# A recurrent stage with weights loaded ahead, small clearing pieces, ScalarE normalizing, and TensorE's step in another order

## The chip, the cores and the metric

One Trainium2 chip, all 8 cores. Each core computes one of 8 sequences of 2048 tokens with 1024 features, without exchange between cores. The time is device microseconds of the slowest core. Engines: PE is TensorE, DVE VectorE, ACT ScalarE, POOL GpSimd, SP SyncE, whose queue issues transfers (as does GpSimd's).

## The reference, cut to what matters

Two layers, each `x = x + s * silu(g)`. The change lies in the first layer's recurrence and the layer norm behind it:

```python
z = causal_conv4(xn @ W_in) + b_conv          # 2 x 1024 features and 32 scores
x_val, x_gate = z[..., :D], silu(z[..., D:2*D])
p_w = exp(clip(score)) * time_w                # per head and position
poly = w0 + w1*x5 - w2*x5**2
merged = [p_w*poly*cos(x5*theta), p_w*poly*sin(x5*theta), p_w]
cs = cumsum(merged, axis=1)                    # over 2048 positions
re, im = num_re/den, num_im/den
rsq = rsqrt(mean(re**2 + im**2) + 1e-5)        # per head and position
y = (re*rsq) @ W_re + (im*rsq) @ W_im;  s = (y * x_gate) @ W_out
x = x + s * silu(ffn(xn));  xn = layernorm(x)
```

Layer 1 behind it (window attention, full attention, a routed mixture of 8 experts) is not changed, but its experts' weights are converted and its token buffer is cleared during the recurrence.

## The kernel before

Every engine runs its own hand-written list; order is set by that list and by semaphores alone. The stages are the front (norm, quantized product), the recurrence (`rec_*`, lines 715 to 1395), projections with the experts, and the two attentions. Stage ends are barriers of four engines; SyncE waits for the first two of them.

The recurrence has 16 items (`it`: 8 groups of 128 features, twice, for two halves of 1024 positions) of 4 steps each (`m`, one theta each), so 64 steps `s`. In step s each engine does:
- **ScalarE** (`rec_scalar`): `sincos(s+1)` writes `trig` (line 1147); then, where there is one, `z_in` copies the z product of the step before out of PSUM into `zr` (line 1112), or `conv_out` copies a convolution into `xv` (1122) or `gate` (1124); `squares(s-1)` (1160); `angle(s+2)` (1136); in every fourth step `slope` (1153).
- **VectorE** (`rec_vector`): `values(s)` (1251), sums of four, a scan and two adds that end `cs` (last instruction at line 1285), `angle(s+2)` (1239); in every fourth step `finish_y` (1296) takes a y tile out of PSUM, and in another `poly` (1229, 1230) prepares the next item with `pwx`.
- **TensorE** (`rec_tensor`): in this order a z product (`project_z`, line 972, steps 3 and 0 of four), a convolution (`project_conv`, 985, steps 1 and 2), the contraction of step s-1 (`contract`: 1047 sums the squares of heads and waits for `sq`, 1057 forms y from `cs`), then half an output tile (1068).
- **GpSimd** carries the scan's end and loads `wz` and pieces of expert weights; **SyncE** (`rec_sync`) clears `xs` (line 895), loads `pwx` (392), writes back expert pieces (903), stores the norms `rn` in HBM (`keep_norm`, 908) and reads them back spread over 128 partitions as `rnx` (`load_norm`, 916), and moves tiles of x.

`scale_of` (1165, 1168) turns a batch's sums into `rn`; `scale_y` (1304) applies `rnx` to y. From step 39 on (`OUT0`), six output tiles run inside the loop: TensorE's halves in positions q = 0 and 1 of four, VectorE's `times_gate` (1313), `residual` (1320), `moments` (1324 to 1327) and `normalize` (1332), ScalarE's `sums` (1175, 1177) and `inv_std` (1182, 1184). Ten more tiles follow the loop. SyncE transposes each normalized tile into `xn_fm` (886), which the router's product (1507) reads.

## Time and profile before

| | |
|---|---|
| median of 3 runs | 1890.09 us (1817.66, 1890.09, 1890.43) |
| profiled execution | 1814.69 us, its span 1813.1 us |
| spans of the 8 cores | 1802.6 to 1813.1 us |
| busy in the span | PE 72%, DVE 64%, ACT 62%, POOL 10% |
| recurrence, from its first instruction to the barrier | 261.6 to about 853 us |

The page cuts the span in 40 slices of 45.3 us; a digit is the busy share in tenths (9 is 90% or more), PEclk the granted TensorE clock in tenths of full speed, DMA the busy share of the transfer engines. The recurrence is the 6th to the 19th digit:

```profile
PE   0047766177776886656999988878888888877884
DVE  8788774498997987876688622267344444426764
ACT  1378245299898997964344322255477777787881
PEclk9997888598897887868999999955899999989997
DMA  8364239554455446249454489823211111031333
```

### The profile page before, as it was taken

To read this page: it belongs to the slowest core of one execution; us is meant where nothing else is said; L and a number is where in the kernel's file an instruction comes from. 1 tells how busy PE (TensorE), PEld (TensorE's weight loads), DVE (VectorE), ACT (ScalarE), POOL (GpSimd) and SP (SyncE) were. 2 spreads that over 40 slices of the span, in tenths; PEclk is the share of its full clock that TensorE was granted. 3 is DMA by queue.
4 is the path that set the end of the run, shared out by engine and by line. 5 is a ranking of instruction groups with operands and counts; after the bars stand their busy time and mean duration, and the time that the engine had idled before them with its cause. 6 is when DMAs were issued, how large, how long until landed. Compare 5 with 4: busy or idle time off the path is not lost.

```text
span 1813.1 us, 19431 instructions; the slowest of 8 cores (1802.6 to 1813.1 us)
## 1 busy us (share of the span) xinstructions
PE 1303.6 (72%) x6648; PEld 541.4 (30%) x6648; DVE 1165.5 (64%) x1892; ACT 1119.7 (62%) x1220; POOL 177.1 (10%) x268
## 2 busy tenths in 40 slices
PE   0047766177776886656999988878888888877884
PEld 0012222032222332222433455556332332212231
DVE  8788774498997987876688622267344444426764
ACT  1378245299898997964344322255477777787881
POOL 2000001021121000000231010032100000000000
PEclk9997888598897887868999999955899999989997
DMA  8364239554455446249454489823211111031333
GB/s 184 93 141 90 53 53 155 120 109 113 105 122 133 113 108 163 82 125 238 131 118 68 135 232 246 231 51 53 47 24 24 24 24 24 24 70 47 93 117 104
DMA packets 157002, 189.92 MB, mean 105 GB/s; under 512 B 113194, under 2 KB 114058, under 8 KB 152650
## 3 DMA queue, kind: packets, MB, share of 16 engines
q1 hardware_dynamic: 138298, 115.58, 25.2%
q0 software_dynamic: 18608, 73.11, 19.7%
q8 instruction: 55, 0.90, 0.2%
q14 instruction: 41, 0.34, 0.1%
HBM read 158.39 MB, written 51.31 MB: 116 GB/s over the span
## 4 chain that ended last, share of the span: by engine, by line
PE 33%; DVE 24%; ACT 16%; DMA 12%; issue 8%; SPq 5%; DVEq 0%; ACTq 0%; POOL 0%; POOLq 0%
PE PS L2173 6%; PE PS L1725 6%; PE PS L2210 4%; PE PS L2193 3%; DVE cs L1278 3%; SPq L895 3%; DMA rnx<-rnd 2%; DMA g<-xs 2%; ACT pt L2296 2%; PE PS L677 2%; SPq L1465 2%; DMA pwx<-pwd 2%; DVE vt L1251 2%; ACT wgu L2296 2%; DVE cs L1281 1%
## 5 line engine op out<-in xcount | busy, mean ns | idle before, releaser
L1147 ACT ACTIVATE trig<-ang 128x2048 bf16<-128x2048 int16 x64 | 122.1, 1908 | 101.4 <-DVE ang L1239 100.1
L1047 PE MATMUL PS<-sq,heads 128*32 128x256 bf16 x512 | 46.9, 313 | 169.0 <-ACT sq L1160 168.8
L2296 ACT ACTIVATE wgu<-PS,negb 128x1024 bf16<-128x1024 f32 (+2 forms) x128 | 122.6, 987 | 35.9 <-PE PS L2193 35.7
L972 PE MATMUL PS<-xn_fm,wz 128*128 128x512 bf16 x512 | 130.0, 413 | 16.9 <-DVEq L134 11.0
L2296 ACT ACTIVATE pt<-PS,negb 128x1024 bf16<-128x1024 f32 (+2 forms) x128 | 121.5, 979 | 31.4 <-PE PS L2193 31.1
L2173 PE MATMUL PS<-RQ,wgu 128*128 128x512 bf16 x512 | 130.3, 401 | 6.8 <-DMA RQ<-wgu 6.8
L1160 ACT ACTIVATE sq<-cs 128x2052 bf16<-128x2052 bf16 x64 | 121.9, 1904 | 0.6 <-DVE cs L1285 0.6
L677 PE MATMUL PS<-wqT,xq_t 128*128 128x512 bf16 x256 | 75.0, 446 | 62.9 <-DMA xq_t<-xq_st 62.9
L1725 PE MATMUL PS<-xn_fm,wgu 128*128 128x512 bf16 x512 | 117.1, 382 | 0.0
L2193 PE MATMUL PS<-RK,RV 64*128 64x512 bf16 (+3 forms) x640 | 88.8, 353 | 36.1 <-ACT pt L2296 15.1
L985 PE MATMUL PS<-zr,wz 128*128 128x512 bf16 x256 | 97.2, 534 | 4.9 <-ACT zr L1112 4.9
L1057 PE MATMUL PS<-cs,wyb 128*128 128x512 bf16 x256 | 86.3, 471 | 0.4 <-DVE g L1296 0.4
L1047 PEld LDWEIGHTS PS<-sq,heads 128*32 128x32 bf16 x512 | 22.1, 104 | 210.8 <-ACT sq L1160 203.9
L1136 ACT ACTIVATE ang<-xv,quarter,thd 128x1024 int32<-128x1024 f32 x64 | 78.9, 1233 | 9.7 <-DVEq L134 9.7
L1567 ACT ACTIVATE wgu<-PS 128x1024 bf16<-128x1024 f32 x30 | 30.7, 1025 | 82.7 <-DMA ys<-wgu 49.8
L972 PEld LDWEIGHTS PS<-xn_fm,wz 128*128 128x128 bf16 x512 | 54.0, 106 | 92.3 <-issue 37.9
L1251 DVE TENSOR_TENSOR vt<-pp,trig 128x2048 bf16<-128x2048 bf16 x64 | 78.1, 1220 | 2.7 <-DVE pp L1230 2.6
L2173 PEld LDWEIGHTS PS<-RQ,wgu 128*128 128x128 bf16 x512 | 52.3, 103 | 74.7 <-issue 26.0
L2296 ACT ACTIVATE xn_fm<-PS,negb 128x1024 bf16<-128x1024 f32 (+2 forms) x64 | 63.4, 990 | 15.4 <-PE PS L2193 15.3
L2224 PE MATMUL PS<-RQ,RK 128*128 128x512 bf16 x256 | 65.8, 408 | 6.5 <-DVE RK L2396 3.2
L2355 DVE TENSOR_SCALAR RK<-PS,bproj 128x512 bf16<-128x512 f32 x32 | 24.0, 751 | 69.9 <-PE PS L2173 69.9
L1725 PEld LDWEIGHTS PS<-xn_fm,wgu 128*128 128x128 bf16 x512 | 50.3, 98 | 61.0 <-issue 1.9
(323 smaller groups left out, 2792.7 us busy)
## 6 DMA issues: line engine op xcount, KB each, us to landing
wz<-l_wz POOLq DMA_DIRECT2D x32, 384.0 KB, 6.1
wgu<-l_we POOLq DMA_DIRECT2D x12, 1024.0 KB, 11.0
we_bf<-wgu SPq DMA_DIRECT2D x12, 1024.0 KB, 7.2
xt<-x SPq DMA_DIRECT2D x8, 1024.0 KB, 7.0
wgu<-l_wproj POOLq DMA_DIRECT2D x32, 256.0 KB, 4.0
RQ<-x SPq DMA_DIRECT2D x16, 512.0 KB, 5.4
out<-RQ SPq DMA_DIRECT2D x16, 512.0 KB, 3.8
xs<-c_zero SPq DMA_DIRECT2D x3, 2560.0 KB, 65.0
```

The lines of the kernel that those rows point to most:

```text
L677: mm = te.matmul(o, K.xq_t[b][:, j * D + ic * 128:j * D + (ic + 1) * 128], K.wqT[:, ic * D + s * 512:ic * D + (s + 1) * 512], start=False, ...
L972: mm = te.matmul(P[:, s * 512:(s + 1) * 512], wz[n % 3][:, dc * 128:(dc + 1) * 128], xn_fm[:, dc * T + h * W + s * 512:dc * T + h * W + s ...
L985: mm = te.matmul(P[:, s * 512:(s + 1) * 512], wz[n % 3][:, 1024 + tap * 128:1024 + (tap + 1) * 128], zr[n % 2][:, s * 512 + tap:s * 512 + ...
L1057: mm = te.matmul(K.PY[:, s2 * 512:(s2 + 1) * 512], K.wyb[:, (r * 4 + m) * 128:(r * 4 + m + 1) * 128], two_phases(K.cs[k], r, s2), start=(m ...
L1136: i = sc.activation(ang[:, 0:W], xv[b][:], AF.Identity, bias=K.quarter[:, 0:1], scale=K.thd[:, c * 4 + m:c * 4 + m + 1])
L1147: sc.activation(K.trig[k][:], part, AF.Sin, bias=0.0, scale=TWO_PI / TURN)._wait_ge(S.ang_v, s + 1).then_inc(S.trig)
L1160: sc.activation(K.sq[k][:], K.cs[k][:], AF.Square, bias=0.0, scale=1.0)._wait_ge(S.cs, s + 1).then_inc(S.sq)
L1251: ve.tensor_tensor(K.vt[:, 0:2 * W].rearrange("p (r k) -> p r k", r=2), bass.AP(K.pp[it % 2], 0, [[W, 128], [0, 2], [1, W]]), K.trig[s % 2 ...
L1725: mm = te.matmul(PS[:, b * 1024 + s * 512:b * 1024 + (s + 1) * 512], K.wp[oc % 2][:, dc * 128:(dc + 1) * 128], X[:, o:o + 512], start=(dc ...
L2173: mm = te.matmul(PS[:, o:o + 512], K.wp[n % 2][:, dc * 128:(dc + 1) * 128], RQ[:, dc * T + (u % 4) * 512:dc * T + (u % 4 + 1) * 512], star ...
L2193: mm = te.matmul(PS[:, a:a + w], KA[64 * r:64 * r + 64, p * T + kt * 128:p * T + (kt + 1) * 128], QA[64 * r:64 * r + 64, p * T + b * 512 + ...
L2296: sc.activation(K.pt[n % NPT][:, 0:width], PS[:, o:o + width], AF.Exp, bias=K.negb2[:, 2 * p + r:2 * p + r + 1], scale=0.125)._wait_ge(S.s ...
```

## The change

One more load of `pwx` stands at the end of the front. The clearing of `xs` comes in 15 pieces of 512 KB, one in every fourth step, instead of three of 2560 KB ahead of the loop; their semaphore is `d_hd`, and placing tokens waits for them. `rn` is no longer stored in HBM: `rnx` is read from the SBUF tile by two transfers. TensorE's step begins with the contraction. The halves of an output tile lie at q = 0 and 2, and `OUT0` is 38. A tile's sum comes from the residual's accumulator on VectorE, the square sum stays on ScalarE, and ScalarE normalizes in `inv_std`. On VectorE, moments and the gate product move to the end of the step. Expert pieces are written back one step later.

```diff
@@ -385,6 +385,7 @@
     sy.dma_start(out=H["pwd"][:, :], in_=K.pw_bf[:]).then_inc(S.d_hd, 16)
     sy.wait_ge(S.d_hd, 16)
     load_pw(sy, K, 0)
+    load_pw(sy, K, 1)
 def load_pw(sy, K, it):
@@ -715,7 +716,7 @@
 NI = 16
 CW, VW = 1026, 4096
-OUT0 = 39
+OUT0 = 38
 BATCHES = [(0, 4), (4, 8), (8, 12), (12, 15), (15, 16)]
 SCALED = {19: (0,), 20: (1,), 21: (2,), 22: (3,), 35: (4,), 36: (5,), 37: (6,), 38: (7,),
           51: (8,), 52: (9,), 53: (10,), 54: (11,)}
@@ -795,7 +796,7 @@
 def out_half(s):
     j, q = divmod(s - OUT0, 4)
-    return (j, q) if 0 <= j < 6 and q < 2 else None
+    return (j, q // 2) if 0 <= j < 6 and q % 2 == 0 else None
 def outs(i, half=1):
@@ -854,7 +855,7 @@
             gp.dma_start(out=K.gw[:], in_=K.H["l1_gw"][:, :]).then_inc(S.d_gw, 16)
         if s % 5 == 2 and s // 5 < 12:
             if s > 5:
-                gp.wait_ge(S.d_wb, 16 * (N_CLEAR + s // 5))
+                gp.wait_ge(S.d_wb, 16 * (s // 5))
             k = s // 5
             piece = K.wgu0[:] if k < 8 else K.wgu0[:].rearrange("p (n d) -> p n d", n=2)
             gp.dma_start(out=piece, in_=expert_piece(K.H["l1_we"], k)).then_inc(S.d_ws, 16)
@@ -891,57 +892,50 @@
             sy.dma_start(out=K.H["xkeep"][i * 128:(i + 1) * 128, :],
                          in_=K.g0[:, i * D:(i + 1) * D]).then_inc(S.d_xk, 16)
-    for n in range(N_CLEAR):
+    def clear(n):
         sy.dma_start(
-            out=bass.AP(K.H["xs"].tensor, n * 1280 * D, [[10 * D, 128], [D, 10], [1, D]]),
-            in_=bass.AP(K.H["c_zero"].tensor, 0, [[D, 128], [0, 10], [1, D]])
-        ).then_inc(S.d_wb, 16)
+            out=bass.AP(K.H["xs"].tensor, n * 256 * D, [[2 * D, 128], [D, 2], [1, D]]),
+            in_=bass.AP(K.H["c_zero"].tensor, 0, [[D, 128], [0, 2], [1, D]])
+        ).then_inc(S.d_hd, 16)
     def keep_piece(k):
         sy.wait_ge(S.d_ws, 16 * (k + 1))
         piece = K.wgu0[:] if k < 8 else K.wgu0[:].rearrange("p (n d) -> p n d", n=2)
         sy.dma_start(out=expert_piece(K.H["we_bf"], k), in_=piece).then_inc(S.d_wb, 16)
-    def keep_norm(n):
-        o = 64 * (n % 2)
-        sy.wait_ge(S.rn, n + 1)
-        sy.dma_start(out=bass.AP(K.H["rnd"].tensor, n * 32 * W, [[512, 2], [W, 32], [1, 512]]),
-                     in_=K.rn[o:o + 64, :]).then_inc(S.d_hd, 16)
-
     def load_norm(it):
         n, c = batch_of(it), it % 8
-        sy.wait_ge(S.d_hd, 16 * (n + 2))
+        sy.wait_ge(S.rn, n + 1)
         if it >= 2:
             sy.wait_ge(S.ys, it - 1)
-        sy.dma_start(out=K.rnx[it % 2][:],
-                     in_=bass.AP(K.H["rnd"].tensor, (n * 32 + 4 * c) * W, [[W, 4], [0, 32], [1, W]])
-                     ).then_inc(S.d_rx[it % 2], 16)
-
-    load_pw(sy, K, 1)
+        for half in TWO:
+            row = 64 * (n % 2) + 32 * half + 4 * c
+            sy.dma_start(out=K.rnx[it % 2][:, 512 * half:512 * half + 512],
+                         in_=bass.AP(K.rn, row * 512, [[512, 4], [0, 32], [1, 512]])
+                         ).then_inc(S.d_rx[it % 2], 16)
+
     for s in range(NS):
         j, q = divmod(s - OUT0, 4)
         if s % 4 == 0 and 1 <= s // 4 < NI - 1:
             sy.wait_ge(S.pp, s // 4)
             load_pw(sy, K, s // 4 + 1)
-        for n, (_, end) in enumerate(BATCHES):
-            if s == 4 * end + 2:
-                keep_norm(n)
         for it in SCALED.get(s + 1, ()):
             load_norm(it)
-        if s % 5 == 4 and s // 5 < 12:
-            keep_piece(s // 5)
+        if s % 4 == 2 and s // 4 < N_CLEAR:
+            clear(s // 4)
+        if s % 5 == 0 and 0 < s // 5 <= 12:
+            keep_piece(s // 5 - 1)
         if s == 30:
             load_x(0)
         if q == 3 and 0 <= j < 6:
             store(j)
             load_x(j + 1)
-        if q == 1 and 0 <= j - 1 < 6:
+        if q == 2 and 0 <= j - 1 < 6:
             turn(j - 1)
     for it in (12, 13, 14):
         load_norm(it)
     load_x(7)
     turn(5)
-    keep_norm(len(BATCHES) - 1)
     load_norm(15)
     load_x(8)
     store(6)
@@ -1078,12 +1072,12 @@
     project_z(te, K, pair("z", 2), 2)
     for s in range(NS):
+        if s > 0:
+            contract(s - 1)
         if z_of(s) is not None:
             project_z(te, K, pair("z", z_of(s)), z_of(s))
         if z_of(s - 2) is not None:
             project_conv(te, K, pair("c", z_of(s - 2)), z_of(s - 2))
-        if s > 0:
-            contract(s - 1)
         if out_half(s) is not None:
             j, half = out_half(s)
             if (j, half) == (0, 0):
@@ -1164,7 +1158,7 @@
         P, o = norm_sums(K, n), 64 * (n % 2)
         sc.activation(P, P, AF.Ln, bias=0.0, scale=1.0 / 256.0)._wait_ge(S.msq, n + 1).then_inc(*K.ac.next())
         if n > 1:
-            sc.wait_ge(S.d_hd, 16 * n)
+            sc.wait_ge(S.ys, BATCHES[n - 2][1])
         sc.activation(K.rn[o:o + 64, :].rearrange("p (i k) -> p k i", k=4),
                       P.rearrange("p (k i) -> p k i", k=4), AF.Exp, bias=0.0,
                       scale=-0.5)._wait_ge(*K.ac.last()).then_inc(S.rn)
@@ -1172,16 +1166,19 @@
     def sums(i):
         g, L = K.sums_x[out_place(i)[0]][0], K.lst1[:, i * 8:(i + 1) * 8]
         unused = K.g0[:, i * D:(i + 1) * D]
-        sc.activation(unused, g, AF.Identity, bias=0.0, scale=1.0,
-                      accum_out=L[:, 0:1])._wait_ge(S.add1, i + 1).then_inc(*K.ac.next())
         sc.activation(unused, g, AF.Square, bias=0.0, scale=1.0,
-                      accum_out=L[:, 1:2])._wait_ge(*K.ac.last()).then_inc(S.sums)
+                      accum_out=L[:, 1:2])._wait_ge(S.add1, i + 1).then_inc(S.sums)
     def inv_std(i):
         L = K.lst1[:, i * 8:(i + 1) * 8]
         sc.activation(L[:, 4:5], L[:, 3:4], AF.Ln, bias=K.epst[:, 0:1],
                       scale=1.0)._wait_ge(S.var1, i + 1).then_inc(*K.ac.next())
-        sc.activation(L[:, 5:6], L[:, 4:5], AF.Exp, bias=0.0, scale=-0.5)._wait_ge(*K.ac.last()).then_inc(S.rstd1)
+        sc.activation(L[:, 5:6], L[:, 4:5], AF.Exp, bias=0.0,
+                      scale=-0.5)._wait_ge(*K.ac.last()).then_inc(*K.ac.next())
+        sc.activation(L[:, 6:7], L[:, 2:3], AF.Identity, bias=0.0,
+                      scale=L[:, 5:6])._wait_ge(*K.ac.last()).then_inc(*K.ac.next())
+        sc.activation(K.g0[:, i * D:(i + 1) * D], K.sums_x[out_place(i)[0]][0], AF.Identity,
+                      bias=L[:, 6:7], scale=L[:, 5:6])._wait_ge(*K.ac.last()).then_inc(S.norm1)
     angle(0)
     sincos(0)
@@ -1191,6 +1188,8 @@
         j, q = divmod(s - OUT0, 4)
         if s + 1 < NS:
             sincos(s + 1)
+        if q == 1 and 1 <= j < 7:
+            inv_std(j - 1)
         if z_of(s - 1) is not None:
             z_in(sc, K, z_of(s - 1), pair_of(K, at["z", z_of(s - 1)]))
         if z_of(s - 3) is not None:
@@ -1206,8 +1205,6 @@
                 scale_of(n)
         if q == 3 and 0 <= j < 6:
             sums(j)
-        if q == 0 and 1 <= j < 7:
-            inv_std(j - 1)
     squares(NS - 1)
     scale_of(len(BATCHES) - 1)
     sums(6)
@@ -1302,7 +1299,7 @@
         y = y_of(K, it // 8, it % 8)
         ve.wait_ge(S.y, it + 1)
         ve.tensor_tensor(y, K.rnx[it % 2][:], y,
-                         ALU.mult)._wait_ge(S.d_rx[it % 2], 16 * (it // 2 + 1)).then_inc(S.ys)
+                         ALU.mult)._wait_ge(S.d_rx[it % 2], 32 * (it // 2 + 1)).then_inc(S.ys)
     def times_gate(i, half, P):
         k, last = out_place(i)
@@ -1317,7 +1314,9 @@
         k, _ = out_place(i)
         g, x = K.sums_x[k]
         ve.wait_ge(S.d_x[k], 16 * d_x_count(i))
-        ve.tensor_tensor(g, g, x, ALU.add)._wait_ge(S.mul1, outs(i)).then_inc(S.add1)
+        ve.scalar_tensor_tensor(out=g, in0=g, scalar=1.0, in1=x, op0=ALU.mult, op1=ALU.add,
+                                accum_out=K.lst1[:, i * 8:i * 8 + 1])._wait_ge(
+            S.mul1, outs(i)).then_inc(S.add1)
     def moments(i):
         L = K.lst1[:, i * 8:(i + 1) * 8]
@@ -1326,11 +1325,6 @@
         ve.tensor_tensor(L[:, 3:4], L[:, 2:3], L[:, 2:3], ALU.mult)._wait_ge(*c_.last()).then_inc(*c_.next())
         ve.scalar_tensor_tensor(out=L[:, 3:4], in0=L[:, 1:2], scalar=1.0 / D, in1=L[:, 3:4],
                                 op0=ALU.mult, op1=ALU.subtract)._wait_ge(*c_.last()).then_inc(S.var1)
-
-    def normalize(i):
-        g, L = K.sums_x[out_place(i)[0]][0], K.lst1[:, i * 8:(i + 1) * 8]
-        ve.tensor_scalar(out=K.g0[:, i * D:(i + 1) * D], in0=g, scalar1=L[:, 2:3],
-                         scalar2=L[:, 5:6], op0=ALU.add, op1=ALU.mult)._wait_ge(S.rstd1, i + 1).then_inc(S.norm1)
     ve.memset(bass.AP(K.vt, 2 * W + 513, [[VW, 128], [W, 2], [1, 1]]), 0.0).then_inc(*c_.next())
     for k in TWO:
@@ -1342,20 +1336,18 @@
         it, m = divmod(s, 4)
         j, q = divmod(s - OUT0, 4)
         values(s)
-        if q == 0 and 1 <= j < 7:
-            moments(j - 1)
-        if q == 1 and 1 <= j < 7:
-            normalize(j - 1)
         for k in SCALED.get(s, ()):
             scale_y(k)
-        if q in (1, 2) and 0 <= j < 6:
-            times_gate(j, q - 1, K.PO)
         sums_of_four(s)
         if m == 1 and it > 0:
             finish_y(it - 1)
         running(s)
         if s + 2 < NS:
             angle(s + 2)
+        if q == 0 and 1 <= j < 7:
+            moments(j - 1)
+        if q in (1, 2) and 0 <= j < 6:
+            times_gate(j, q - 1, K.PO)
         if q == 2 and 0 <= j < 6:
             residual(j)
         if m == 3 and it + 1 < NI:
@@ -1680,6 +1668,7 @@
         load_wp(gp, K, oc + 2)
         if oc == 0:
             gp.wait_ge(S.d_xk, 16 * 2 * N_KEPT)
+            gp.wait_ge(S.d_hd, 16 * (1 + N_CLEAR))
             gp.wait_ge(S.pos, 1)
         if oc < 8:
             place_tokens(gp, K, 2 * oc)
...
```

## Rows read from the trace of the kernel before

**Rows 1.** Waits, 261 to 800 us: engine line waited for: total us, times, longest.
```profile
DVE ut L1229 <- DMA pwx<-pwd: 51.8, 1, 51.8
...
ACT trig L1147 <- DVE ang L1239: 100.1, 28, 52.2
...
DVE yhx L1304 <- DMA rnx<-rnd: 7.5, 1, 7.5
```

**Rows 2.** Timeline of SyncE's queue, start us, us, engine line op.
```profile
261.56 46.66 SPq L895 DMA_DIRECT2D xs<-c_zero  x3
308.26 23.12 SPq L392 DMA_DIRECT2D pwx<-pwd  x2
```

**Rows 3.** Timeline of VectorE, the last instruction of chosen steps.
```profile
290.11 0.43 DVE L1285 TENSOR_TENSOR cs<-cs,vt 128x512 bf16<-128x512 bf16 x1
...
367.70 0.43 DVE L1285 TENSOR_TENSOR cs<-cs,vt 128x512 bf16<-128x512 bf16 x1
...
375.91 0.43 DVE L1285 TENSOR_TENSOR cs<-cs,vt 128x512 bf16<-128x512 bf16 x1
...
382.40 0.43 DVE L1285 TENSOR_TENSOR cs<-cs,vt 128x512 bf16<-128x512 bf16 x1
...
393.38 0.43 DVE L1285 TENSOR_TENSOR cs<-cs,vt 128x512 bf16<-128x512 bf16 x1
...
594.49 0.43 DVE L1285 TENSOR_TENSOR cs<-cs,vt 128x512 bf16<-128x512 bf16 x1
...
794.85 0.43 DVE L1285 TENSOR_TENSOR cs<-cs,vt 128x512 bf16<-128x512 bf16 x1
```

**Rows 4.** Timeline of ScalarE over two regular steps.
```profile
386.34 1.90 ACT L1160 ACTIVATE sq<-cs 128x2052 bf16<-128x2052 bf16 x1
...
393.21 1.90 ACT L1160 ACTIVATE sq<-cs 128x2052 bf16<-128x2052 bf16 x1
...
396.34 1.91 ACT L1147 ACTIVATE trig<-ang 128x2048 bf16<-128x2048 int16 x1
398.15 1.01 ACT L1112 ACTIVATE zr<-PS 128x1024 bf16<-128x1024 f32 x1
399.06 1.90 ACT L1160 ACTIVATE sq<-cs 128x2052 bf16<-128x2052 bf16 x1
```

**Rows 5.** Timeline of TensorE there; in brackets idle time and releaser.
```profile
395.16 0.62 PE L1047 MATMUL PS<-sq,heads 128*32 128x256 bf16 x8 [0.40 <-ACT sq L1160]
...
396.59 3.62 PE L972 MATMUL PS<-xn_fm,wz 128*128 128x512 bf16 x16
...
402.45 3.79 PE L985 MATMUL PS<-zr,wz 128*128 128x512 bf16 x8
...
408.82 1.89 PE L985 MATMUL PS<-zr,wz 128*128 128x512 bf16 x8
```

**Rows 6.** Timeline of TensorE behind pauses.
```profile
279.45 1.04 PE L1047 MATMUL PS<-sq,heads 128*32 128x256 bf16 x8 [2.76 <-ACT sq L1160]
...
413.97 0.62 PE L1047 MATMUL PS<-sq,heads 128*32 128x256 bf16 x8 [3.26 <-ACT sq L1160]
...
723.23 1.04 PE L1047 MATMUL PS<-sq,heads 128*32 128x256 bf16 x8 [2.83 <-ACT sq L1160]
...
725.88 5.30 PE L972 MATMUL PS<-xn_fm,wz 128*128 128x512 bf16 x16
```

**Rows 7.** Timeline of ScalarE and VectorE, in the second half.
```profile
693.22 1.28 ACT L1182 ACT_TABLE_LOAD   x1
...
718.33 1.22 DVE L1320 TENSOR_TENSOR sgt<-sgt,xres 128x1024 f32<-128x1024 f32 x1
```

**Rows 8.** Timeline of SyncE's queue, the first norms.
```profile
437.42 0.55 SPq L908 DMA_DIRECT2D rnd<-rn  x1
444.02 1.14 SPq L916 DMA_DIRECT2D rnx<-rnd  x2
```

**Rows 9.** Timeline of TensorE, the router's product.
```profile
863.03 3.13 PE L1507 MATMUL PS<-gw,xn_fm 128*128 128x8 bf16 x112 [19.40 <-DMA xn_fm<-g]
```

More of the change, by code:

```diff
@@ L61 @@
     "ys": 0,
-    "outmm": 0, "mul1": 0, "add1": 0, "sums": 0, "var1": 0, "rstd1": 0, "norm1": 0,
+    "outmm": 0, "mul1": 0, "add1": 0, "sums": 0, "var1": 0, "norm1": 0,
     "d_ws": 0, "d_wb": 0, "d_l1c": 0, "d_xk": 0, "d_sc": 0, "d_xb": 2, "d_we": 3, "d_ys": 2,
@@ L1366, in tail_out @@
         residual(i)
-    normalize(5)
     for it in (12, 13, 14):
@@ L1375, in rec_vector @@
     moments(6)
-    normalize(6)
-    for i in range(8, 18):
+    for i in range(8, 17):
         if i < 16:
@@ L1381, in rec_vector @@
             moments(i - 1)
-        if i > 8:
-            normalize(i - 2)
 NE = 8
-N_CLEAR = 3
+N_CLEAR = 15
 NBLK = T // 256 + NE - 1
@@ L2464, in build @@
     K.dtmp("pwd", (32, T), BF16)
-    K.dtmp("rnd", (len(BATCHES) * 32, W), BF16)
     K.dtmp("xkeep", (N_KEPT * 128, D), BF16)
@@ L2561, in gpsimd @@
         stage_end(gp, K, 2)
-        gp.wait_ge(K.S.d_wb, 16 * (N_CLEAR + 12))
+        gp.wait_ge(K.S.d_wb, 16 * 12)
         load_wp(gp, K, 0)
```

## The prediction

> **What bounds the kernel now.** I read the waits of the recurrence (261 to 800 us), then SyncE's queue at its start, then VectorE, ScalarE and TensorE in order of time over some regular steps. The largest single wait is VectorE's 51.8 us for `pwx`; ScalarE's 52.2 us wait beside it is the same pause seen from the other engine [rows 1]. Its cause is the order of SyncE's queue: three clearing transfers of 2560 KB occupy the queue for 46.7 us from 261.6, and the two loads of `pwx` behind them start at 308.3 and take 23 us to issue [rows 2].
>
> Outside that pause, the last instruction of VectorE's step (line 1285) is the step's clock. From 367.7 to 393.4 four steps take 25.68 us; a step that also finishes a y tile takes 6.49 of them [rows 3]. ScalarE is almost as full: between 390 and 402 us it starts each instruction as the last one ends. Its squares end at 388.24, 395.11 and 400.96, so a step lasts 6.87 us (the one with slope and gate) or 5.85 [rows 4]. TensorE is the least loaded, and what I look at there is only when its results are ready. The squares end at 395.11, the contraction starts at 395.16, the product behind it at 396.59, and that one is done at 400.21 [rows 4, 5].
>
> **The early weights.** `load_pw(1)` moves ahead of the stage, where nothing is queued, and costs one issue of some 0.6 us on SyncE while VectorE works on the decay sums. The wait of 51.8 us goes [rows 1]. What is late next is `pwx` for item 2: it now stands behind one piece of 512 KB, a fifth of one of the old ones, and has four steps. The same 7.7 MB is written, one piece in every fourth step. Price of the whole: -51.8; if the jam came back, 0.
>
> **TensorE's order** is the part that costs. A product of step s now comes behind the contraction of s-1, and that one waits for ScalarE's squares of s-1. ScalarE wants the product in its next step, after one angle and one sine: in the trace of before it starts reading at 398.15, 3.04 us after the squares ended. The product that stands behind that contraction needs until 400.21 [rows 4, 5]. So ScalarE would wait 2.1 us, and everything on it moves. Now it doesn't, because the product that it reads was issued one contraction earlier.
>
> Squares' end to squares' end, by kind of step:
> - the two steps with a z product: 1.43 (contraction, 395.16 to 396.59) + 3.62 + 2.81 (the zr pass and squares, 398.15 to 400.96) + 0.09 for the two hand-overs = 7.95 each;
> - the step with the value convolution (3.79, its operand is strided): 1.43 + 3.79 + 2.9 + 0.1 = 8.2;
> - the step with the gate convolution (1.89): 3.4 after the squares, and ScalarE wants it after some 4.1, because the slope stands between. It stays 6.87 [rows 4, 5].
>
> Four steps come to 31.0 us instead of 25.68. ScalarE's and TensorE's orders are fixed, so this is a floor, whatever VectorE does.
>
> It can be worse. TensorE now pauses for 2.9 us in each such step (zr pass and squares). In the recurrence there are five pauses of 2.6 to 3.1 us ahead of a contraction, and all five times the clock was at its lower level (1.2 GHz) afterwards, fully or nearly so; the first is at 279.45, and the last at 723.23. There contraction and product take 2.65 and 5.30 instead of 1.43 and 3.62. After a pause of 3.26 at 413.97 the contraction still ran at the upper level (2.4 GHz) [rows 6]. At the lower level a z step costs 2.9 more, the value convolution 1.2, the gate one about 0.7, together 7.7. I take two thirds, 5.1: 36.1 us for four steps. Nothing is taken off on the bound of the upper level, and the full 7.7 is the other bound.
>
> **First half**, 290.1 to 594.5: 304.4 us, 252.6 without the pause, nine times four steps [rows 3]. After: 9 x 36.1 = 325, and 4 for two batch scales on ScalarE that the wait hides only in part: 329, so +76 (bounds +30 and +100). The first three steps, where contraction and convolution come late too: +4, an estimate from the same rows.
>
> **Second half**, 594.5 to 794.9: 200.4 us, six times four steps, 33.4 each [rows 3]. Here the output tiles come in. The second half tile of TensorE moves to the step of a z product and stands behind it, and VectorE wants it at the end of the same step. From the end of the squares in that step: 1.43 + 3.62 + 1.89 = 7.0 until it is ready; the gate product 0.7 (half of the elements of the residual's 1.22) and residual 1.25 [rows 7]; then VectorE's next step of 6.5 [rows 3], whose angle releases ScalarE at 15.5. Sine, conversion and squares, as in 396.34 to 400.96, end at 20.2 [rows 4]. The slope step adds 6.87 plus `inv_std` with normalization: two table loads of 1.28 [rows 7], three small ones at some 0.2 and a pass like zr's 1.0, 4.3 in sum: 31.4. The z step behind it adds 7.95: 39.3 us for one round, against 33.4. Six rounds, one of them without `inv_std`: 231.5, +31; with two thirds of 5.8 us (two z steps at the lower clock) in each, +54 (bounds +31 and +66). VectorE is rid of its normalization (0.8), but it is the one that waits; ScalarE exchanges one sum pass for one normalization, equal.
>
> **The norms** no longer go through HBM. Before, `rn` leaves ScalarE at 437.4, the copy is issued, SyncE waits, and `rnx` is issued only at 444.0 [rows 8]. That gain of 6.6 us matters only where VectorE waits: in the first half it now has idle time there anyway, and the 7.5 us of [rows 1] are within the 200.4 that I replaced. The new read takes four partitions 32 times each. The only other read of `rn` is the 64 KB copy, landed within those 6.6 us, so four times the bytes could be 26 us at worst; and 4 us, as now, at best. I take the lower end, because another step of VectorE covers each later load.
>
> The Trainium skill (SBUF — State Buffer, Door 1: The DMA port swizzle) says that a DMA's rate depends on how many of 16 ports its partitions reach and that partitions 0 to 3 share one, measured at 27.6 GB/s. By that page a 256 KB `rnx` would be estimated at some 10 us, which leaves the sum as it is and would put rival 3 below at half of the chance I give it. No row here shows the new read.
>
> **Other moves.** Keeping an expert piece moves one step back on SyncE, and GpSimd's next load waits for it; two steps, 11 us or more, remain between them. The last clearing piece is issued in step 58, so the new wait ahead of placing tokens finds it done. ScalarE's wait ahead of `rn` now asks for scales that are eight steps old. Nothing for these.
>
> **Tail.** VectorE loses a pass a tile, ScalarE keeps its number. But the router waits 19.4 us for the transposes' landing [rows 9], a queue that the change leaves. I take -2 (bounds 0 and -8). Everything later only shifts.
>
> **Sum:** -51.8 + 4 + 76 + 54 - 2 = +80. The profiled execution took 1814.7 us (span 1813.1): 1895 us, 4.4% more. The median of the runs shown, 1890.1, lies 75 us above that execution and 72 above the lowest run, and nothing in the trace accounts for it. I forecast at the level of the profiled execution and let the range's upper end reach towards the other.
>
> **Rivals.**
> 1. *The clock stays up* (chance 0.2). For it: the mean granted clock is 0.8 to 0.9 in this stage, and 413.97. Against: all five pauses of this length. It gives -51.8 + 4 + 30 + 31 - 2 = +11, 1826 us.
> 2. *ScalarE doesn't become the bound* (0.12), the other side. Place: ScalarE's read of the z product. It decides if product and contraction are ready within some 3.3 us of the squares, or the wait falls into idle time that ScalarE has while VectorE leads. For it: VectorE led until now. Against: that idle time is only 25.68 less the 24.4 of its four steps. It would give 1814.7 - 51.8 - 7.5 = 1755.
> 3. *The norms' read is slow and clogs SyncE's queue* (0.08). It decides from some 18 us a tile, two steps with a scale; at 26 us, eight waits of 7 us: 1895 + 56 = 1951.
> 4. The load was not what VectorE waited for, another transfer jammed takes its place: within my forecast's upper margin, no chance of its own.
>
> My forecast has 0.6. Its own range by the bounds of the clock (1826 is the end without any lower level): 1850 to 1931. The range of 8 in 10, **1815 to 1950**, takes in rival 1 and leaves out rival 2, part of rival 3 and a twentieth above. About 2%, 36 us, can be told from no change. Slower by more: 0.66 (0.6 of the forecast, less a little, and rival 3); within: 0.22; faster: 0.12.
>
> **What would show it.** Right: the 51.8 us wait for `pwx` gone; ScalarE's conversions of zr and xv with waits of 2 to 5 us for TensorE, which has none now; four steps of the first half at 31 to 38 us on VectorE's clock; VectorE waiting some 5 to 10 us for the output product once a round; a lower granted clock in the recurrence. Wrong: zr and xv without waits, steps at 25.7 us; then rival 2 holds. Stretched waits for `rnx` at each scale would be rival 3.

## The result, and the profile after

The changed kernel takes 1930.7 us in the median of four runs (1924.8 to 1932.4). Against runs of the kernel before on the same chip that is a ratio of **1.0629 [1.0583, 1.0675]**: slower by some 114 us (6.3%), where the prediction had +80. Executions in which one die ran slower at a lower clock are left out of every ratio and every median here, so a ratio stands against about 1815 us of before, and not against medians of 1854 or 1890 us that include them. The profiled execution took 1929.24 us, its span 1927.6, against 1814.69 and 1813.1.

The page after, the lines that answer to those shown of before. The recurrence is now the 6th to about the 21st digit (a slice is 48.2 us):

```profile
PE   0056756665675666555679998877788888877885
DVE  8788777766864766564648762117643444335775
ACT  1377257676765678575534422235467777777882
PEclk9988887887866678777789999895599999988997
DMA  7454145433635445845764548872311111120223
```

VectorE's and ScalarE's nines of before are gone: on all three engines most digits are 5 to 7. No engine is full, and the waits below show a chain of engines that wait for one another; the granted clock is 0.6 to 0.8 for much of the stage.

VectorE's clock, the rows that answer to [rows 3] (ends of steps 3, 39 and 63), then the router's product that answers to [rows 9]:

```profile
294.78 0.43 DVE L1282 TENSOR_TENSOR cs<-cs,vt 128x512 bf16<-128x512 bf16 x1
...
638.62 0.43 DVE L1282 TENSOR_TENSOR cs<-cs,vt 128x512 bf16<-128x512 bf16 x1
...
893.79 0.43 DVE L1282 TENSOR_TENSOR cs<-cs,vt 128x512 bf16<-128x512 bf16 x1
...
975.03 2.14 PE L1495 MATMUL PS<-gw,xn_fm 128*128 128x8 bf16 x75 [14.64 <-DMA xn_fm<-g]
```

With the same rows of before this splits the difference by the prediction's terms. A is step 3's row; B runs from there to step 39's, less the wait for `pwx` where there is one; C goes from step 39 to 63; T from there to the router's product.

| | before | after | difference | predicted |
|---|---|---|---|---|
| wait for `pwx` | 51.8 | 0 | -51.8 | -51.8 |
| A | 290.1 | 294.8 | +4.7 | +4 |
| B | 252.6 | 343.8 | **+91.2** | +76 |
| C | 200.4 | 255.2 | +54.8 | +54 |
| T | 68.2 | 81.2 | **+13.1** | -2 |

These add up to +112.0, and what follows the router adds 2.5. Two terms missed, B by 15 and T by 15. This is the slowest core; by the medians of the eight cores B came to 343, C to 256 and T to 75, so that T missed by some 9.

The waits of the changed kernel from 255 to 920 us (columns as in [rows 1]):

```profile
ACT zr L1106 <- PE PS L966: 80.9, 24, 4.9
...
DVE sgt L1310 <- PE PS L1062: 46.7, 6, 11.9
DVE yh L1301 <- DMA rnx<-rn: 41.2, 8, 7.1
DVE cs L1275 <- PE PS L1051: 36.0, 19, 3.9
DVE g L1301 <- DMA rnx<-rn: 32.7, 5, 10.8
...
ACT xv L1116 <- PE PS L979: 19.2, 12, 3.4
DVE yhx L1301 <- DMA rnx<-rn: 10.4, 2, 6.4
```

`zr` and `xv` wait for their products as predicted, and `sgt` for the output product once a round. VectorE also waits for the contraction before it ends `cs`, which the prediction did not name. But the three lines of `rnx`, 84.3 us in 15 waits, come to more than any of these. The kernel before waited 26.4 us in 6 for them, loop and tail together; the 7.5 us that [rows 1] show and the prediction counts are only one of its lines:

```profile
  DMA rnx<-rnd: 26.4, 6
```

The prediction gave the norms' read nothing.

Two regular z steps on ScalarE, and TensorE beside them, answer to [rows 4, 5]:

```profile
305.68 1.03 ACT L1106 ACTIVATE zr<-PS 128x1024 bf16<-128x1024 f32 x1 [4.82 <-PE PS L966]
306.60 1.90 ACT L1154 ACTIVATE sq<-cs 128x2052 bf16<-128x2052 bf16 x1
...
309.72 1.91 ACT L1141 ACTIVATE trig<-ang 128x2048 bf16<-128x2048 int16 x1
313.63 1.03 ACT L1106 ACTIVATE zr<-PS 128x1024 bf16<-128x1024 f32 x1 [2.00 <-PE PS L966]
```

```profile
308.55 0.61 PE L1041 MATMUL PS<-sq,heads 128*32 128x256 bf16 x8 [2.91 <-ACT sq L1154]
...
309.98 3.61 PE L966 MATMUL PS<-xn_fm,wz 128*128 128x512 bf16 x16
...
316.51 0.62 PE L1041 MATMUL PS<-sq,heads 128*32 128x256 bf16 x8 [2.91 <-ACT sq L1154]
...
318.54 3.81 PE L979 MATMUL PS<-zr,wz 128*128 128x512 bf16 x8
325.36 1.04 PE L1041 MATMUL PS<-sq,heads 128*32 128x256 bf16 x8 [3.00 <-ACT sq L1154]
```

This is the prediction's loop: contraction from 308.55 behind the squares, z product from 309.98, done at 313.59, read at 313.63; from one read of `zr` to the next 7.95 us, and ScalarE waits 2.00. After the pauses of 2.91 at 308.55 and 316.51, each behind a z product, the contraction's first part still took 0.61 and 0.62 us (upper level of the clock); after that of 3.00 at 325.36, behind the value convolution, it took 1.04 (lower).

SyncE's queue at the first norms answers to [rows 8]; behind it, VectorE's first scale:

```profile
426.66 4.96 SPq L913 DMA_DIRECT2D rnx<-rn  x2
431.68 1.32 SPq L896 DMA_DIRECT2D xs<-c_zero  x1
433.09 5.78 SPq L913 DMA_DIRECT2D rnx<-rn  x2
438.97 3.12 SPq L393 DMA_DIRECT2D pwx<-pwd  x1
```

```profile
439.90 0.69 DVE L1301 TENSOR_TENSOR yh<-rnx,yh 128x1024 bf16<-128x1024 bf16 x1 [7.09 <-DMA rnx<-rn]
```

The pair of reads for one tile now holds the queue for 5 to 6 us, where [rows 8] issued the reads of two tiles in 1.14. The tail shows the price by itself, since nothing covers it there:

```profile
894.53 0.69 DVE L1301 TENSOR_TENSOR g<-rnx,g 128x1024 bf16<-128x1024 bf16 x1 [0.31 <-DMA rnx<-rn]
...
904.89 0.69 DVE L1301 TENSOR_TENSOR g<-rnx,g 128x1024 bf16<-128x1024 bf16 x1 [9.66 <-DMA rnx<-rn]
...
916.40 0.69 DVE L1301 TENSOR_TENSOR g<-rnx,g 128x1024 bf16<-128x1024 bf16 x1 [10.82 <-DMA rnx<-rn]
```

One tile's norms came 10.4 us after those of the tile before, the next one's 11.5 us later. From 895 to 903 us, where nothing but norms had been issued until the load of x at 899.28 behind them, the core's transfer engines moved the first 16 figures of this (slices of 0.5 us from 895 to 915):

```profile
GB/s 25 23 20 23 25 25 25 25 27 25 23 25 25 23 20 23 92 154 297 324 130 136 101 29 14 25 25 25 25 51 49 44 38 20 2 6 47 47 37 34
```

### The profile page after: what moved, and what is told of

Its sections match the earlier page's. It is cut to its first block, busy times and chain, and to the rows that moved or that the text cites. A ratio compares the mean times of both kernels' runs of the same rounds, so it can differ in the third digit from the quotient of the medians.

```text
span 1927.6 us, 19450 instructions; the slowest of 8 cores (1910.0 to 1927.6 us)
## 1 busy us (share of the span) xinstructions
PE 1342.4 (70%) x6648; PEld 552.7 (29%) x6648; DVE 1159.3 (60%) x1892; ACT 1130.7 (59%) x1220; POOL 172.6 (9%) x268
## 4 chain that ended last, share of the span: by engine, by line
PE 44%; ACT 17%; DVE 13%; DMA 10%; issue 8%; SPq 7%; DVEq 0%; ACTq 0%; POOL 0%; POOLq 0%
PE PS L2162 5%; PE PS L966 5%; PE PS L1714 5%; DMA rnx<-rn 4%; PE PS L2199 4%; ACT sq L1154 4%; PE PS L1051 3%; PE PS L2182 3%; PE PS L979 3%; DMA g<-xs 3%; SPq L887 2%; ACT pt L2285 2%; SPq L913 2%; PE PS L678 2%; ACT wgu L2285 2%
## 5 line engine op out<-in xcount | busy, mean ns | idle before, releaser
L1041 PE MATMUL PS<-sq,heads 128*32 128x256 bf16 x512 | 52.3, 341 | 201.3 <-ACT sq L1154 201.3
L966 PE MATMUL PS<-xn_fm,wz 128*128 128x512 bf16 x512 | 138.3, 432 | 12.3 <-DVEq L134 11.0
L1051 PE MATMUL PS<-cs,wyb 128*128 128x512 bf16 x256 | 106.6, 562 | 38.2 <-DVE g L1293 23.1
L2182 PE MATMUL PS<-RK,RV 64*128 64x512 bf16 (+3 forms) x640 | 89.2, 355 | 36.1 <-ACT pt L2285 15.0
L979 PE MATMUL PS<-zr,wz 128*128 128x512 bf16 x256 | 103.2, 561 | 3.0 <-ACT zr L1106 3.0
L1106 ACT ACTIVATE zr<-PS 128x1024 bf16<-128x1024 f32 x32 | 32.7, 1023 | 84.7 <-PE PS L966 84.7
```

Source lines behind the costliest of these rows:

```text
L966: mm = te.matmul(P[:, s * 512:(s + 1) * 512], wz[n % 3][:, dc * 128:(dc + 1) * 128], xn_fm[:, dc * T + h * W + s * 512:dc * T + h * W + s ...
L979: mm = te.matmul(P[:, s * 512:(s + 1) * 512], wz[n % 3][:, 1024 + tap * 128:1024 + (tap + 1) * 128], zr[n % 2][:, s * 512 + tap:s * 512 + ...
L1051: mm = te.matmul(K.PY[:, s2 * 512:(s2 + 1) * 512], K.wyb[:, (r * 4 + m) * 128:(r * 4 + m + 1) * 128], two_phases(K.cs[k], r, s2), start=(m ...
L2182: mm = te.matmul(PS[:, a:a + w], KA[64 * r:64 * r + 64, p * T + kt * 128:p * T + (kt + 1) * 128], QA[64 * r:64 * r + 64, p * T + b * 512 + ...
```

## The experiments

**Theory N.** The two terms that missed are the norms' read: its four source partitions are neighbours and share one way out, so a tile of 256 KB takes some 10 us and holds SyncE's queue. **Rival R.** They are the new order: a lower clock than assumed, or waits that the forecast did not count, and the `rnx` waits only show time that VectorE would have lost anyway. The first three kernels each add one part of the change to the kernel before.

| kernel | ratio to before, 95% | A | B | C | T |
|---|---|---|---|---|---|
| before | 1 | 290.1 | 252.6 | 200.4 | 68.2 |
| e1_order | 1.0422 [1.0350, 1.0494] | 292.7 | 313.7 | 220.3 | 68.8 |
| e2_norms | 1.0308 [1.0212, 1.0403] | 288.6 | 284.5 | 211.3 | 88.5 |
| e3_early | 0.9700 [0.9634, 0.9766] | 287.9 | 258.2 | 201.4 | 69.2 |
| e4_after_old_order | 1.0063 [1.0027, 1.0098] | 289.0 | 280.3 | 222.4 | 77.8 |
| e5_after_hbm_norms | 1.0381 [1.0328, 1.0434] | 290.4 | 327.5 | 253.2 | 63.3 |
| e6_after_both_undone | 0.9753 [0.9706, 0.9800] | 290.0 | 254.8 | 210.2 | 64.8 |
| e7_order_busy | 1.0264 [1.0224, 1.0305] | 291.8 | 289.4 | 217.3 | 69.5 |
| e8_norms_spread | 0.9930 [0.9899, 0.9960] | 290.1 | 246.0 | 194.0 | 67.5 |
| e9_early_ports | 0.9660 [0.9614, 0.9705] | 290.4 | 250.2 | 194.4 | 68.6 |
| e10_old_order_ports | 0.9707 [0.9659, 0.9755] | 287.4 | 250.3 | 207.5 | 61.7 |
| e11_after_halves_01 | 1.0522 [1.0446, 1.0597] | 297.4 | 354.4 | 235.6 | 83.4 |
| e12_old_order_ports_halves_01 | **0.9623 [0.9577, 0.9669]** | 290.5 | 250.0 | 191.9 | 61.1 |

The ratios come from several runs each; A, B, C and T come from one profiled execution, on its slowest core. In the changed kernel the eight cores gave B from 334 to 346, C from 249 to 262 and T from 72 to 81 (with the order alone, e1, 314 to 316, 220, and 68 to 70), so a difference of some 10 us that rests on the slowest core alone is not read from them. Where B excludes a wait for `pwx`, that was 45.3 to 51.8 us.

**The order alone.** Before, with the contraction moved to the head of TensorE's step:

```diff
     for s in range(NS):
+        if s > 0:
+            contract(s - 1)
         if z_of(s) is not None:
...
-        if s > 0:
-            contract(s - 1)
```

> The kernel before with one edit: TensorE's step begins with the contraction. Theory O (the order costs): the z product and the value convolution come 2 us or more after ScalarE wants them. Four steps of the first half take 31.0 us with the clock at its upper level and up to 38.7 at the lower, instead of 25.68; I expect 36, so +90 us in the first half (9 times four steps) and +20 to +40 in the second, 6 to 7% slower in all, with waits of ScalarE for zr of 60 us or more. Rival: the order costs nothing that counts and the slow read of the norms explains the changed kernel: within 10 us of the kernel before, and no waits for zr.

It costs 4.2%, 77 us, and not the 6 to 7% expected: 61 in B, where 90 were expected, and 20 in C. The waits appear that the prediction named, and VectorE's for the contraction beside them:

```profile
ACT zr L1112 <- PE PS L972: 61.5, 22, 4.8
...
DVE sgt L1313 <- PE PS L1068: 30.9, 12, 7.6
DVE cs L1278 <- PE PS L1057: 30.8, 17, 3.0
...
ACT xv L1122 <- PE PS L985: 20.0, 9, 3.4
```

B is 34.9 us for four steps: over the floor of 31.0, under the forecast of 36.1. So rival R does not hold as the place of what was missed: the new order alone costs less than forecast.

**The norms alone.** Before, with `rnx` read from the SBUF tile as in the change (`keep_norm` dropped):

```diff
+        for half in TWO:
+            row = 64 * (n % 2) + 32 * half + 4 * c
+            sy.dma_start(out=K.rnx[it % 2][:, 512 * half:512 * half + 512],
+                         in_=bass.AP(K.rn, row * 512, [[512, 4], [0, 32], [1, 512]])
+                         ).then_inc(S.d_rx[it % 2], 16)
```

> The kernel before with one edit: the norms are read from the SBUF tile by two transfers for each item, not through HBM. Theory N (a read of four partitions, 32 times each, is slow): rnx lands some 10 us after its issue where it took 5, two in flight take longer still, VectorE waits 50 us or more for rnx in the loop and the tail instead of 26, and the kernel is 25 to 60 us (1.5 to 3.5%) slower. Rival (the trip through HBM saved): about 6 us less at each of five batches, of which 5 to 20 us show, 0.3 to 1% faster.

It costs 3.1% by itself, 56 us: +32 in B, +11 in C, +20 in T. That the norms' read costs this much is shown, and R is refuted as the whole cause: here TensorE's order is the old one. Why it is slow, e8 below tests.

**The early weights alone**, with the 15 clearing pieces:

> The kernel before with one edit: the second load of pwx ahead of the stage and the clearing in 15 pieces of 512 KB spread over the steps. Theory: the wait of 51.8 us for pwx goes and no other takes its place: 48 to 53 us (2.7%) faster, 1763 us where the kernel before takes 1815. Rival (the jam moves): the pieces delay wz, pwx or rnx, and less than 30 us is gained.

3.0% faster, 54 us: the 51.8 us of [rows 1] and little else. No load jammed in its place.

**Undoing one part of the change.** e4 puts the old order into the changed kernel, e5 gives it back `keep_norm` and the read from HBM, e6 does both.

> The changed kernel with one edit undone: products and convolutions stand ahead of the contraction again, all else as changed (norms from SBUF, halves of an output tile in q 0 and 2, ScalarE normalizes). Theory O: ScalarE's waits for zr and xv vanish and four steps of the first half are back at 25.7 us except where rnx is late: 90 to 120 us less than the changed kernel, 1815 to 1840 us. Rival (norms and the place of the output halves cost most): less than 50 us is won back.

> The changed kernel with one edit undone: the norms go through HBM again. Theory N as it stood alone (e2: +56 us): 50 to 60 us less than the changed kernel, 1870 to 1880 us, and VectorE's 84 us of waits for rnx come down to 30 or less. Rival (the order's own idle time covers the slow read): less than 25 us is won back.

> The changed kernel with the order and the norms' path undone; what is left of the change is the early load, the small pieces, ScalarE's normalization and the place of the output halves. If the rest is worth nothing it stands where e3 stands, 1769 us. My sum for it: the halves' later place costs up to 20 us in the second half, ScalarE's normalization shortens the tail by 2 to 5: 1765 to 1790. Rival: the rest is a gain of its own, below 1760.

The old order wins back 100 us (medians of 1930.7 and 1830.5). The old norms win back 42 to 45 us (medians; ratios), not the 50 to 60 expected nor the 56 that they cost alone. With both undone the kernel takes 1771 us, as e3_early does. So the order and the norms are the whole loss, 159 us. By e4 against e6 the norms cost 59 us with the old order and by e5 42 with the new one: the new order leaves VectorE idle time behind ScalarE in which part of a late `rnx` would be lost anyway. By e5 against e6 the order costs 117 us in this company and not 77; some 20 of the difference lie in C and hang on the halves' place (e11 below). What is left of the change (ScalarE's normalization, the halves' new place) comes to about nothing against e3: C is 9 us longer, T 4 shorter.

**How much of the order's cost is the clock.** e7 is e1 with eight more matmuls of 512 columns in each step below 38, behind the products; nothing reads their result:

```diff
+        if s < 38:
+            for k in range(8):
+                te.matmul(K.PO, K.wyb[:, 0:128], xn_fm[:, k * 512:k * 512 + 512], start=True, stop=True)
```

> The kernel of e1 (contraction first) with 8 more matmuls of 512 columns, whose result nothing reads, behind TensorE's work in each of the first 38 steps. They shorten TensorE's pauses from 2.9 to about 1.2 us and are done before the next squares. Theory O with the clock: contraction and product stay at the upper level, four steps of the first half take 31 to 32 us where e1 has 35, so 20 to 35 us less than e1 by step 38. Rival (the lower level has no part, or the added work delays contractions): no change, or slower than e1.

More work on TensorE makes the kernel faster than e1, by 29 to 34 us (ratios; medians). B falls by 24 us to 289.4, or 32.2 for four steps, close to the floor of 31.0. The windows from 300 to 590 us, e1's first, then e7's (busy PE, PEld, DVE, ACT, POOL; granted clock, DMA share, GB/s):

```profile
300.00:590.00 290.00, 163.91 (x677) 59.63 (x674) 187.48 (x262) 179.26 (x125) 36.45 (x75) 0.79 0.45 97
```

```profile
300.00:590.00 290.00, 209.84 (x976) 82.71 (x973) 196.40 (x275) 192.96 (x136) 36.34 (x76) 0.86 0.44 99
```

The granted clock is 0.86 instead of 0.79 (the kernel before had 0.82 in this stretch). So some 24 of the order's 61 us in B go when the clock is mostly up; the other 37 are the chain itself, with what is left of the lower level. The prediction had the chain at +30 without any lower level.

**Is it the place of the source partitions?** e8 is e2 with the start and the stride of the source rows changed: the four rows lie 8 partitions apart instead of side by side. It leaves out the right norms and applies those of other heads; the transfers' shape, size and number are the same.

```diff
-            row = 64 * (n % 2) + 32 * half + 4 * c
+            row = 64 * (n % 2) + 32 * half + c
...
-                         in_=bass.AP(K.rn, row * 512, [[512, 4], [0, 32], [1, 512]])
+                         in_=bass.AP(K.rn, row * 512, [[8 * 512, 4], [0, 32], [1, 512]])
```

> The kernel of e2, but the four source rows of each norms' transfer are 8 partitions apart instead of next to each other (so the norms used are of other heads; bytes, rows and number of transfers are the same). Port theory: four partitions of one port give way to four ports, rnx lands in 4 to 6 us and the time falls back to that of the kernel before or a little below, 1805 to 1825 us. Rival (reading SBUF this way, or two transfers of 1 KB rows, is slow in itself): as e2, 1875 to 1885 us.

This separates it cleanly: a ratio of 1.0308 to before with neighbours (1878.0 us), of 0.9930 with rows 8 apart (1806.1). The issue of these transfers on SyncE (shortest, median and longest ns), e2's first, then e8's:

```profile
L912 SPq DMA_DIRECT2D rnx<-rn x32: 537/1234/11127, 433.7 to 857.8; - x32
...
  DMA rnx<-rn: 88.0, 15
```

```profile
L912 SPq DMA_DIRECT2D rnx<-rn x32: 537/585/3530, 436.8 to 789.1; - x32
...
  DMA rnx<-rn: 10.6, 4
```

The second line of each is VectorE's idle time ahead of them: 88.0 us in 15 waits against 10.6 in 4. The bytes, the shape and the number of transfers are the same, only the place differs: the slow read and the blocked queue went together, and which partitions the source lies on decided both. Against the 26.4 us in 6 of before, the waits are 16 us shorter than through HBM, which is about the gain of 0.7%.

**Versions that keep the gain.** To spread the rows and still get the right norms, head 4c + a must lie on partition 8a + c. The constant that sums squares by head and the one that adds the two sides set this, at no cost in instructions:

```diff
-            kex[4 * cc + r // 32, cc, r] = 1
+            kex[8 * (r // 32) + cc, cc, r] = 1
```

e9 is e3 with that; e10 is the changed kernel with that and the old order.

> The kernel before with the early load, the small pieces and the norms read from SBUF, where head 4c+a now has its row on partition 8a+c (host constants for the heads' sums are permuted), so that the four rows of a transfer lie 8 partitions apart and the result is the reference's. If the two gains add up (e3: 0.970, e8: 0.993) the ratio is 0.963, 1753 us, faster than every kernel so far. Rival (the spread clearing delays the norms' transfers in the same queue): no better than e3, 1769 us.

> The changed kernel with the old order of TensorE's step and the permuted heads. Against e9 it tells what ScalarE's normalization and the later place of the output halves are worth with both faults mended. e6 against e3 says nothing (1771 to 1769): 1750 to 1760 us. Rival: the faster tail shows once the norms are there early: 1745 us or below.

Against e4, which differs from it only in the place of the heads, e10 wins 62 us (1830.5 to 1768.3). It is still 8 us above the 1750 to 1760 expected. e9, at 0.9660, is 12 us below e3 in the median, but their intervals overlap, as those of e10 and e3 do. e10's C, 207.5, is 13 us longer than e9's, and so it is on every core (207 to 209 against 194 to 199).

**The place of the output halves.** e11 is the changed kernel, e12 is e10, each with the halves back at q = 0 and 1:

```diff
-    return (j, q // 2) if 0 <= j < 6 and q % 2 == 0 else None
+    return (j, q) if 0 <= j < 6 and q < 2 else None
```

> The changed kernel with the second output half back in the step after the first (q 0 and 1), all else as changed, the new order too. My loop for the second half (z product and output half in series behind the squares, then VectorE's gate, residual and step) says that the z step loses the half: the wait of 11 us for the output product once a round goes, and 15 to 30 us are won in the second half. Rival (that wait is slack that nothing needs): less than 5 us.

> The kernel of e10 with the output halves at q 0 and 1. If their place costs something also with the old order (e6 took 210 us for the second half of the loop, e3 201), 5 to 9 us less than e10. Rival: no difference.

In e12 C falls by 16 us to 191.9 (5 to 9 were expected), and it has the lowest median, 1749.2 us (its interval overlaps that of e9): early weights, spread heads, ScalarE's normalization, old order, old halves. In e11 the wait for the output product shrinks from 46.7 us in 6 to 7.5 in 3, and C by 20 us, on every core (233 to 237 against 249 to 262). In the medians 12 of the 15 to 30 us expected show. The intervals of e11 and of the changed kernel overlap, so its total settles nothing; C does. B, which has no output tiles, came out 11 us longer on the slowest core, but 4 by the medians of the eight cores, which is within their spread.

## Why the prediction was right or wrong

*The sign and the bound.* Slower by over 2% had 0.66, and 1930.7 lies in the range of 1815 to 1950. The total was 34 us short: +80 against +114.5 on the profiled executions.

*Early weights*, -51.8: right (e3, -54). `pwx` for item 2 did not become late.

*The first three steps*, +4: +4.7.

*The floor of the new order*, 31.0 for four steps: right as a mechanism. A z step takes 7.95 us in the trace, as worked out, and the waits for `zr` and `xv` are there. With the clock mostly up (e7) four steps took 32.2.

*The clock*: a miss of size. Against "all five pauses of this length", in the changed kernel's recurrence 43 contractions follow a pause of 2.5 to 3.5 us, and 17 of their first parts ran at the lower level, 20 at the upper, 6 between. What the prediction did not ask is what TensorE did before the pause. Over the eight cores 148 of 159 contractions whose pause came behind a z product ran at the upper level, and 6 at the lower; behind a convolution it was 31 of 173 at the upper and 126 at the lower. e1 says the same: 119 of 120 at the upper behind a z product, 124 of 176 at the lower behind a convolution. Of the five pauses of before only one stood behind a z product, at 571.91, and after it the contraction took 0.74, nearer to the upper level's 0.62 than to 1.04:

```profile
565.32 3.61 PE L972 MATMUL PS<-xn_fm,wz 128*128 128x512 bf16 x16
571.91 0.74 PE L1047 MATMUL PS<-sq,heads 128*32 128x256 bf16 x8 [2.98 <-ACT sq L1160]
```

The first part does not speak for its whole step, though. In the changed kernel the clock also fell within a step:

```profile
343.93 0.62 PE L1041 MATMUL PS<-sq,heads 128*32 128x256 bf16 x8 [2.92 <-ACT sq L1154]
...
346.07 4.58 PE L966 MATMUL PS<-xn_fm,wz 128*128 128x512 bf16 x16
```

So the size of the term cannot be had by counting pauses and multiplying by 7.7. Its size comes from e1: 34.9 for four steps less the floor of 31.0, 3.9 where 5.1 were taken. Rival 1 was partly true: the clock stayed up for part of each round.

*The first half*, +76: the order alone gave +61. With the rest of the change in company and the norms back in HBM (e5) it was +74.9, and on the other cores of that run +65 to +76. So the match with 76 is partly luck: the clock was 11 us too dear in nine times four steps (36.1 against 34.9), and 4 to 15 us that e1 does not have came from elsewhere. Those were not separated. The remaining 16 us of the 91.2, or 22 by the medians of the eight cores, are the norms.

*The second half*, +54: right with its mechanism, if not to the microsecond. e5, without the slow norms, has +52.8 (+47 to +49 on the other cores), and the changed kernel +54.8. Once a round VectorE waits for the output product, 46.7 us in 6 waits, 7.8 each (5 to 10 were expected):

```profile
701.14 0.69 DVE L1310 TENSOR_TENSOR sgt<-PS,g 128x512 f32<-128x512 f32 x1 [11.30 <-PE PS L1062]
...
709.75 1.91 ACT L1141 ACTIVATE trig<-ang 128x2048 bf16<-128x2048 int16 x1 [5.35 <-DVE ang L1236]
```

Here the wait of 11.30 makes the angle late, and ScalarE's sine waits 5.35 for it: the chain from output product to angle to sine, by which the round's 39.3 us were worked out. e11 shows that 20 us of it hang on where the second half tile stands. With the order alone (e1) C grew by 20; the place of the halves costs as much again, and more than with the old order, where it costs 16 (e10 against e12; e6 against e3, which differ by the rest of the change too, gives 9).

*The norms*, nothing: **this is the step that failed**, in the words "I take the lower end, because another step of VectorE covers each later load". Both halves of it were wrong. The lower end, 4 us as now, was taken by likeness to a read from HBM; the read from four neighbouring partitions takes 10 to 11.5 us a tile. And the cover was counted for one load, while the loads follow each other (on the queue at 426.66 and 433.09) and behind them in the queue stand `pwx` and the next pair (5 to 6 us an issue). In the tail, where no step covers anything, -2 became +13 (+7 by the medians of the eight cores); with the norms from HBM (e5) it is -4.9, inside the bounds of 0 and -8. In sum: alone 56 us, in the changed kernel 42 to 45, somewhat more than the 34 by which the total was short. The wait that it started from was also too small, 7.5 us of [rows 1] where the kernel before waits 26.4.

That is rival 3's mechanism, priced too high and given too little. It was to decide "from some 18 us a tile, two steps with a scale". It decided at 10 us, and what waited was also the queue behind it; it gave 84.3 us of waits in 15, 58 more than before, instead of 56 in eight.

The trace bounds the rate: the core moved 20 to 27 GB/s while the norms' reads ran, and 256 KB at 25 GB/s are 10.5 us, as the 10.4 and 11.5 us between the scales of the tail. The Trainium skill (SBUF — State Buffer, Door 1: The DMA port swizzle) has partitions 0 to 3 on one port, measured at 27.6 GB/s, and 32 to 35 on the same one; by that, both of a tile's reads go through one port, and rows 8 apart reach four. The trace agrees, and so does e8. The prediction quoted the page and worked out some 10 us from it, and then left the sum as it was instead of putting them in place of the 4 us.

*Rival 2* (ScalarE doesn't become the bound): refuted by e1, which adds the order alone and costs 77 us.

*What stays open*: the 4 to 15 us of the first half named above, and how the cost of the order would fall if the clock were held up in the second half too; e7 was busy only below step 38.

## What to carry to other kernels

Price a transfer by the partitions it starts from, not by its bytes alone: a read that fans four neighbouring partitions out to 128 ran at 25 GB/s, and the same read from rows 8 partitions apart turned a loss of 3.1% into a gain of 0.7%. Permuting a constant puts the right rows there at no cost in instructions. Where an engine's product is issued one stage ahead of its consumer, putting it behind something that waits for that consumer's last result closes a loop, and its length can be worked out from a few rows of before. When a bound runs from 4 to 26 us, test its middle against the cover, with all that stands behind it in the queue. And when a few cases of before show one level of the clock, look at what the engine did ahead of each before taking it over to other steps.

## What the runs showed of the hardware

- A slow transfer makes slow issues. The issue of one of the norms' reads took from 0.54 to 11.1 us in e2, and at most 3.5 in e8, where only the source rows lie elsewhere. In the tail of the changed kernel SyncE sat 9.46 us on a transpose behind such a pair and a load of x; in e5, with the norms in HBM, the transposes from 892 to 911 us took 1.25 to 2.71:

```profile
895.30 3.78 SPq L913 DMA_DIRECT2D rnx<-rn  x2
...
902.63 9.46 SPq L887 DMA_TRANSPOSE xn_fm<-g  x1
```

- Matmuls that nobody needs can pay: with 976 records between 300 and 590 us instead of 677 the granted clock rose from 0.79 to 0.86, and the 36 steps of B took 24 us less.
- Pauses of almost one length (2.9 to 3.0 us) were followed by either level of the clock, and which one it was went with what TensorE did ahead of the pause: behind a z product 148 of 159 contractions of the changed kernel started at the upper level, behind a convolution 126 of 173 at the lower.
